# One pipeline order for self attention, cross attention and feed-forward pairs in the last stage of an eight-layer kernel

**Profiler page.** One profiled execution on the slowest core, in us unless ns is written; L12 is line 12 of the kernel. 1 busy time (PEld: TensorE's weight loads), 2 busy tenths in 40 slices (PEclk: granted clock), 3 DMA queues, 4 the chain that ended last, 5 costly groups with the idle time before them and its releaser, 6 DMA issues. The chain is left out here.

```text
span 1650.7 us, 43928 instructions
## 1 busy us (share of the span) xinstructions
PE 1350.2 (82%) x15232; PEld 1038.2 (63%) x15232; DVE 1054.8 (64%) x3243; ACT 841.4 (51%) x2219; POOL 533.2 (32%) x974
## 2 busy tenths in 40 slices
PE   5999988899499997407999599999559947788787
PEld 3677755555266665406999477787449945566566
DVE  4788847988799987723444466774612225799655
ACT  2566645767577674421222155555124426777565
POOL 3555411111111101770000464563520038832332
PEclk9999995767699998558999799999669976699698
DMA  4432310000000000115777221111113311101001
GB/s 130 145 113 107 118 58 2 2 3 2 12 23 23 22 23 21 42 52 154 206 205 206 81 57 43 44 52 56 42 57 117 115 50 43 37 23 30 1 14 39
DMA packets 104048, 106.03 MB, mean 64 GB/s; under 512 B 11712, under 2 KB 87488, under 8 KB 103744
## 3 DMA queue, kind: packets, MB, share of 16 engines
q1 hardware_dynamic: 76096, 77.46, 15.1%
q0 software_dynamic: 8192, 16.79, 3.6%
q10 hardware_dynamic: 19584, 9.44, 1.9%
HBM read 66.95 MB, written 36.70 MB: 63 GB/s over the span
## 5 line engine op out<-in xcount | busy, mean ns | idle before, releaser
L2436 ACT ACTIVATE e_silu<-e_H 128x256 f32<-128x256 f32 x120 | 42.5, 382 | 162.8 <-DVE e_y L2391 89.7
L2525 PE MATMUL e_H<-e_xT,e_w_up 128*128 128x256 f32 x480 | 111.9, 383 | 0.0
L479 ACT ACTIVATE a_PT<-a_ST 128x1024 f32<-128x1024 f32 x64 | 65.5, 1023 | 78.1 <-PE a_ST L546 78.1
L434 DVE TENSOR_REDUCE a_mx<-a_S 128x8 f32<-128x1024 f32 x64 | 78.1, 1221 | 33.1 <-PE a_S L519 32.9
L2525 PEld LDWEIGHTS e_H<-e_xT,e_w_up 128*128 128x128 f32 x480 | 89.4, 193 | 10.8
L2378 DVE TENSOR_TENSOR e_h<-e_silu,e_H 128x256 f32<-128x256 f32 x120 | 47.7, 420 | 58.0 <-ACT e_silu L2436 57.8
L519 PE MATMUL a_S<-a_qkM,a_qk 32*128 32x512 f32 x256 | 79.2, 697 | 6.1 <-DVE a_mx L434 6.1
L1419 ACT ACTIVATE a_h<-a_SO,a_w_down 128x256 f32<-128x256 f32 x128 | 50.2, 474 | 65.2 <-PE a_SO L1587 65.2
L1335 DVE COPY a_rowsT<-a_pK 128x256 f32<-128x256 f32 x32 | 13.6, 425 | 108.1 <-PE a_pK L1576 108.1
L1360 ACT ACTIVATE a_xT<-a_pQ 128x128 f32<-128x128 f32 (+1 forms) x44 | 14.3, 325 | 122.2 <-PE a_pQ L1449 88.8
L1188 POOL DMA_INDIRECT slots_in<-R,r_put x64 | 63.0, 984 | 37.3 <-DVE r_put L1305 20.0
(11 more groups left out here) (425 smaller groups left out, 4158.2 us busy)
## 6 DMA issues: line engine op xcount, KB each, us to landing
slots_in<-Y SPq DMA_DIRECT2D x32, 512.0 KB, 3.2
e_w_up<-in_f_dram SPq DMA_DIRECT2D x40, 384.0 KB, 3.2
e_w_down<-in_f_dram SPq DMA_DIRECT2D x40, 192.0 KB, 3.0
e_rows<-slots_in SPq DMA_DIRECT2D x40, 128.0 KB, 2.8
slots_out<-e_y ACTq DMA_DIRECT2D x40, 128.0 KB, 2.7
a_cV<-in_ctxT_dram SPq DMA_DIRECT2D x64, 64.0 KB, 1.8
a_rows<-slots_in SPq DMA_DIRECT2D x32, 128.0 KB, 2.1
slots_out<-a_y ACTq DMA_DIRECT2D x32, 128.0 KB, 1.9
```

The lines of the kernel that those rows point to most:

```text
L434: nc.vector.tensor_reduce(mx[:, p % 2, 2 * half:2 * half + 2], S[:, :, :].rearrange("p g (h k) -> p g h k", k=D), AX, ALU.max).then_inc(s_ ...
L479: nc.scalar.activation(PT[:, p % 2, 2 * half:2 * half + 2].rearrange("p g h k -> p g (h k)"), ST[:, :, :], ACT.Exp, scale=SCALE).then_inc( ...
L2525: i = nc.tensor.matmul(H[:, banks * p + b, CHUNK * c:CHUNK * (c + 1)], up[:, p, at:at + P], xT[:, p, :], start=True, stop=True)
```

**Timings so far.**

- time, median of 3: 1646.72 us
- time of the profiled execution: 1652.48 us
- span in the profile: 1650.7 us
- TensorE busy: 1350.2 us (82%)
- VectorE busy: 1054.8 us (64%)
- ScalarE busy: 841.4 us (51%)
- GpSimd busy: 533.2 us (32%)
- the last stage, projections of the first pair to the end: 1362.4 to 1650.7 us

**Task.**

```
x = x + _L3_xattn_ref(_layernorm(x), ctx_1024, ...)
x = x + _L3_ffn_ref(_layernorm(x), ...)

# _L3_xattn_ref, all in float32
x = layer_norm(x + self_attn(x, Wq1, Wk1, Wv1), ln1_g, ln1_b)
x = layer_norm(x + cross_attn(x, context, Wq2, Wk2, Wv2), ln2_g, ln2_b)
h = relu(x @ fc1_w + fc1_b) @ fc2_w + fc2_b
x = layer_norm(x + h, ln3_g, ln3_b)
# both attentions mask the keys from the count of nonzero scores in a sequence's first row on,
# self attention the later keys too

# _L3_ffn_ref: x_prev is x shifted by one token
r = sigmoid((mu_r * x + (1 - mu_r) * x_prev) @ W_r)
k = (mu_k * x + (1 - mu_k) * x_prev) @ W_k
out = r * (square(relu(k)) @ W_v)
```

**Patch.** One list, `tail_order`, gives the kind of each of the 48 slots: six self attention pairs, four times self and cross, six times self, cross and feed-forward, four times cross and feed-forward, two cross and six feed-forward. The steps look up the unit of their slot in it. Because attention and feed-forward now use the PSUM banks by turns, `turns` works out for each slot which use of a bank stood before it, and TensorE waits for that one. The count of a sequence's first row moves into the bank of the scores; the gates `pR` and `pK` share one bank and are signalled together. VectorE's `affine` comes after `affine_z` and `add_h`, TensorE's `product` after `scores`, and `transpose_n` last; `product` writes the bank of the attention output.

```diff
+def tail_order():
+    kinds = ["s"] * 6 + ["s", "c"] * 4 + ["s", "c", "m"] * 6 + ["c", "m"] * 4 + ["c"] * 2 + ["m"] * 6
+    seen = {k: 0 for k in "scm"}
+    order = []
+    for k in kinds:
+        order.append((k, seen[k]))
+        seen[k] += 1
+    return order
+
+def turns(n, uses):
+    taken = [(q, who(q)) for t in range(n + max(lag for lag, _ in uses)) for lag, who in uses
+             for q in [t - lag] if 0 <= q < n and who(q)]
+    return {q: before for (q, _), (_, before) in zip(taken[1:], taken)}
...
-        pL, pT, pO = [ps(n, [P, 512]) for n in ("pL", "pT", "pO")]
-        pH, pD, pN, pR, pK, pW = pQ, pV, pT, pO, pL, pS[:, 0]
+        pT, pO, pRK = [ps(n, [P, 512]) for n in ("pT", "pO", "pRK")]
+        pH, pD, pN, pW = pQ, pV, pT, pO
+        pR, pK = pRK[:, 0:2 * D], pRK[:, 2 * D:]
...
-            pipeline(pool, 3 * NU, [
+            pipeline(pool, N, [
                 (2, in_self(lambda u, p: n_in.pool_rstd(pool, u, p))), (0, in_self(gather)),
-                (L + 4, in_both(lambda u, p, i2: n_out.pool_rstd(pool, u, p))),
+                (L + 4, in_both(lambda u, p, i, cross: n_out.pool_rstd(pool, u, p))),
...
-            pipeline(dve, 3 * NU, [
-                (L + 2, in_both(nonzero)), (L + 5, in_both(lambda u, p, i2: n_out.vector_shift(dve, u, p))),
+            pipeline(dve, N, [
+                (L + 2, in_both(nonzero)),
+                (L + 5, in_both(lambda u, p, i, cross: n_out.vector_shift(dve, u, p))),
                 (2, in_self(lambda u, p: n_in.vector_shift(dve, u, p))), (L + 4, in_both(add_z)),
-                (1, in_self(add_rows)), (L + 2, in_both(softmax)), (L + 5, in_both(affine)),
-                (L + 3, in_mlp(affine_z)), (L + 2, in_mlp(lambda v, p: norm.vector_shift(dve, v, p))),
-                (L + 1, in_mlp(add_h)), (L + 6, in_mlp(finish)),
+                (1, in_self(add_rows)), (L + 2, in_both(softmax)), (L + 3, in_mlp(affine_z)), (L + 1, in_mlp(add_h)),
+                (L + 5, in_both(affine)), (L + 2, in_mlp(lambda v, p: norm.vector_shift(dve, v, p))),
+                (L + 6, in_mlp(finish)),
                 (L + 3, in_mlp(lambda v, p: last.vector_shift(dve, v, p)))], straight=True)
...
             def gates(v, p):
-                done(act, s_r, v)
+                done(act, s_k, v)
                 free(act, s_ro, v)
-                nc.scalar.activation(r[:, p, :], pR[:, 0:2 * D], ACT.Sigmoid).then_inc(s_rs, 1)
-                done(act, s_k, v)
-                nc.scalar.activation(k1[:, p, :], pK[:, 0:2 * D], ACT.Relu).then_inc(s_k1, 1)
+                nc.scalar.activation(r[:, p, :], pR, ACT.Sigmoid).then_inc(s_rs, 1)
+                nc.scalar.activation(k1[:, p, :], pK, ACT.Relu).then_inc(s_k1, 1)
...
+            turn_q = turns(N, [(L, both_use(s_qks)), (L, mlp_use(s_hs))])
+            turn_v = turns(N, [(L + 1, mlp_use(s_z)), (L, both_use(s_vs))])
+            turn_t = turns(N, [(L + 3, both_use(s_pts)), (L + 4, mlp_use(s_nts))])
+            turn_o = turns(N, [(L + 4, both_use(s_y)), (L + 6, mlp_use(s_ro))])
...
-            pipeline(pe, 3 * NU, [
-                (L + 4, in_both(product_v)), (L + 6, in_mlp(product)), (L + 5, in_mlp(mixes)), (L, transpose_x),
+            pipeline(pe, N, [
+                (L + 4, in_both(product_v)), (L + 5, in_mlp(mixes)), (L, transpose_x),
                 (L + 1, in_mlp(output)), (L + 2, in_both(first_rows)), (L + 3, in_both(transpose_p)),
-                (L + 4, in_mlp(transpose_n)), (L + 1, in_both(scores)), (L, in_both(project)),
-                (L, in_mlp(hidden))], straight=True)
+                (L + 1, in_both(scores)), (L + 6, in_mlp(product)), (L, in_both(project)),
+                (L, in_mlp(hidden)), (L + 4, in_mlp(transpose_n))], straight=True)
```

More of the change, by code:

```diff
@@ L1683, in tail_stage @@
     SCALE = 8 ** -0.5
-    L, C, M = 3, NU, 2 * NU
+    L = 3
+    order = tail_order()
+    N = len(order)
+    both = [at for at in order if at[0] != "m"]
+    nth = {at: n for n, at in enumerate(both)}
+    self_of, cross_of = [[nth[k, i] for i in range(NU)] for k in "sc"]
     with ExitStack() as ctx:
@@ L1716, in tail_stage @@
         s_h, s_hs, s_ho, s_z, s_zg, s_x = [sem(n) for n in ("h", "h_out", "h_down", "z", "z_gain", "x")]
-        s_mu, s_mix, s_nt, s_nts, s_r, s_rs, s_k, s_k1, s_k2, s_w, s_ro, s_end = [sem(n) for n in (
-            "mu", "mixed", "nt", "nt_out", "r", "r_out", "k", "k1", "k2", "w", "r_times_w", "end")]
+        s_mu, s_mix, s_nt, s_nts, s_rs, s_k, s_k1, s_k2, s_w, s_ro, s_end = [sem(n) for n in (
+            "mu", "mixed", "nt", "nt_out", "r_out", "k", "k1", "k2", "w", "r_times_w", "end")]
         combine = Combine(net, net.routing, sem)
@@ L1726, in in_self, with step, x_in @@
         def in_self(fn):
-            return lambda u, p: fn(u, p) if u < C else None
-        def in_cross(fn):
-            return lambda u, p: fn(u - C, p) if C <= u < M else None
+            return lambda q, _: fn(order[q][1], order[q][1] % 2) if order[q][0] == "s" else None
         def in_both(fn):
-            return lambda u, p: fn(u, p, "2" if u >= C else "1") if u < M else None
+            def step(q, _):
+                kind, i = order[q]
+                if kind != "m":
+                    u = nth[kind, i]
+                    fn(u, u % 2, i, kind == "c")
+            return step
         def in_mlp(fn):
-            return lambda u, p: fn(u - M, p) if u >= M else None
-        def x_in(u, t):
-            return tile_of(R, u, t) if u < C else tile_of(Y, u - C, t)
+            return lambda q, _: fn(order[q][1], order[q][1] % 2) if order[q][0] == "m" else None
+        def x_in(i, cross, t):
+            return tile_of(Y if cross else R, i, t)
         @block.sync
@@ L1747, in load_context @@
                 if v >= 2:
-                    sp.wait_ge(s_v, C + v - 1)
+                    sp.wait_ge(s_v, cross_of[v - 2] + 1)
                 sp.dma_start(cT[:, p], ctxT[:, 2 * v:2 * v + 2, :]).then_inc(s_cT[p], 16)
@@ L1791, in add_rows, with nonzero @@
                 n_in.vector_moments(dve, u, p, lambda t: tile_of(X, u, t))
-            def nonzero(u, p, i2):
+            def nonzero(u, p, i, cross):
                 done(dve, s_S, u)
@@ L1796, in nonzero, with softmax @@
                 for t in range(2):
-                    i = nc.vector.tensor_scalar(nz[:, p, t], pS[:, p, T * t:T * t + T], 0.0, 0.0,
+                    op = nc.vector.tensor_scalar(nz[:, p, t], pS[:, p, T * t:T * t + T], 0.0, 0.0,
                                                 ALU.not_equal, ALU.add, accum_out=count[:, p, t:t + 1])
-                i.then_inc(s_nz, 1)
-            def softmax(u, p, i2):
+                op.then_inc(s_nz, 1)
+            def softmax(u, p, i, cross):
                 done(dve, s_L, u)
-                if u >= C:
-                    i = nc.vector.tensor_scalar(limit[:, p], pL[:, 0:2], BIG, None, ALU.mult)
-                else:
-                    i = nc.vector.tensor_scalar(limit[:, p], pL[:, 0:2], BIG, w("causal"), ALU.mult, ALU.min)
-                i.then_inc(s_lim, 1)
+                if cross:
+                    op = nc.vector.tensor_scalar(limit[:, p], pS[:, p, 256:258], BIG, None, ALU.mult)
+                else:
+                    op = nc.vector.tensor_scalar(limit[:, p], pS[:, p, 256:258], BIG, w("causal"), ALU.mult, ALU.min)
+                op.then_inc(s_lim, 1)
                 done(dve, s_lim, u)
@@ L1810, in softmax @@
                 for t in range(2):
-                    i = nc.vector.scalar_tensor_tensor(masked[:, p, t], w("steps64"), limit[:, p, t:t + 1],
+                    op = nc.vector.scalar_tensor_tensor(masked[:, p, t], w("steps64"), limit[:, p, t:t + 1],
                                                        pS[:, p, T * t:T * t + T], ALU.add, ALU.min)
-                i.then_inc(s_mask, 1)
+                op.then_inc(s_mask, 1)
                 done(dve, s_mask, u)
@@ L1819, in softmax, with add_z @@
                                         ).then_inc(s_sub, 1)
-            def add_z(u, p, i2):
+            def add_z(u, p, i, cross):
                 done(dve, s_o, u)
@@ L1827, in add_z, with affine @@
                 for t in range(2):
-                    i = nc.vector.scalar_tensor_tensor(y[:, p, t], o2[:, t, 0:D], rden[:, p, t],
-                                                       x_in(u, t), ALU.mult, ALU.add)
-                i.then_inc(s_y, 1)
+                    op = nc.vector.scalar_tensor_tensor(y[:, p, t], o2[:, t, 0:D], rden[:, p, t],
+                                                        x_in(i, cross, t), ALU.mult, ALU.add)
+                op.then_inc(s_y, 1)
                 done(dve, s_y, u)
                 n_out.vector_moments(dve, u, p, lambda t: y[:, p, t])
-            def affine(u, p, i2):
+            def affine(u, p, i, cross):
                 done(dve, n_out.s_out, u)
-                nc.vector.tensor_tensor(y[:, p], y[:, p], w("a3_g" + i2).unsqueeze(1).broadcast_to([P, 2, D]),
```

(127 more changed lines are left out.)

10 lines of the change are left out of this document (3 added, 7 removed).

**Outcome.** Slower: a run takes 3.3% more time than it did.

The kernel got slower: 1699.93 us (median of 8 runs, 1694.47 to 1707.33) for 1645.87 us before (8 runs), a ratio of 1.0328 (95% interval 1.0308 to 1.0349), or 54 us.

What follows compares the result with a forecast made beforehand. It took VectorE's work as the floor of a mixed triple. Six triples saving 12 us and the self-cross and cross-feed-forward couples 7 more made 19 us off 1646.7: 1628 us, range 1610 to 1645.

Steps and rivals of the forecast that it cites:

- three kinds of slot have different limits: Last 290 us: gathers limit self attention, VectorE cross attention, TensorE feed-forward; 16.8 us for one pair of each kind.
- the gathers: GpSimd's four per self attention pair, about 0.97 us each, hold the pace there; in mixed triples they no longer count.
- self-cross couple: One self and one cross attention slot in turn: from 10.4 to about 9.5 us, four of them.
- the floor of a self-cross-feed-forward triple: VectorE's work in one slot of each kind, 12.6 us; triple taken as 14.8 for 16.8, six saving 12 us.
- four cross-feed-forward couples: Cross attention and feed-forward slots in turn: from 10.3 to 9.4 us each.
- its strongest rival: Engine orders and bank turns tie all engines: each of 48 slots 5.85 us, end at 1659 us; slower given 0.11.
- TensorE at 3.2 us for a self attention slot: TensorE's work in a triple: 3.2 us for each attention slot, 5.5 for feed-forward, 11.9 in all, below VectorE's 12.6.

**Why the prediction was wrong.**

It forecast 1628 us, 19 us faster; measured were 1699.93, 54 us slower than 1645.87.

**What held.** The three kinds of slot have different limits, and mixing adds no work for VectorE (207.1 us busy in the stage before, 208.7 after). Where self attention alternates with cross attention the gathers do stop holding the pace, as was forecast: GpSimd's busy time falls from 16.4 to 13.4 of 20 us. But that saved no time. A self-cross couple took 10.2 us, for 10.3 before and 9.5 forecast.

**The step that failed.** The prediction took the busiest engine's work, VectorE's 12.6 us, as the floor of a self-cross-feed-forward triple and added 2.2 us for waits, 14.8 in all for 16.8 before. Measured are 114.8 us for six triples, 19.1 each, and 64.7 us for the four cross-feed-forward couples, 16.2 each, where it had put 9.4. VectorE was busy for 9 to 13 of 20 us there. The slots aren't set by the busiest engine but by a closed chain, since every engine goes through its steps in one order and a step that waits holds all behind it (in the slot of a triple shown above TensorE stood idle 1.85 and 1.75 us that way). In the trace of the triples this chain runs through ScalarE, TensorE, VectorE and GpSimd and is back at the same step after 19.7 us. The prediction named such a coupling as its strongest rival, at 5.85 us for every slot and 1659 us in all, and put it aside because a cross slot takes 3.9 us with the same chain. But that chain holds no feed-forward steps. The rival was priced too low as well: the mixed slots took 6.4 us each in the triples and 8.1 in the couples.

The floor itself was mis-sized too. The prediction counted TensorE at 3.2 us for a self attention slot, as if at the full clock, where the profile before gives 15.4 of 20 us, or 5.0 us a slot, at a granted 0.59. In the triples TensorE was busy for 14.2 us each and VectorE for 13.0, so TensorE was the busier one, and still 5 us below the measured 19.1.

**The main cause** is feed-forward slots run in turn with attention slots, in engine orders that close longer chains of waits. When only self and cross attention alternated, feed-forward came last and one step of VectorE was put back, the kernel took 0.997 of the time before; with the same step put back and the change's own order, 1.0215, 40 us more. Three parts are told apart; each was measured beside different others, so they don't add up to 54 us exactly:

- *The place of one step.* The change put the shift of the feed-forward's norm behind `add_h` on VectorE, and `add_h` waits for the output matmuls of its slot. ScalarE's `apply_z`, which needs the shift, then waited for them as well, and so did the mixes behind it. With the old order of slots the changed kernel took 1.0266 of the time before, its feed-forward slots 8.77 us for 6.43; with that step alone ahead of `add_h` it took 0.9971, 49 us less. In the change's own order it was worth 19 us (1.0328 to 1.0215). The prediction looked at `transpose_n` and at the turns on the banks, and priced nothing of this move.
- *Table loads.* With Exp and Sigmoid in turn the trace has a load ahead of the first Exp and one at each of the 19 changes between the two: 20 loads of 1.283 us in the stage instead of 2, which the prediction left out altogether. With the sigmoid written by Tanh one load was left and the changed kernel took 1.0242 for 1.0328, 14 us; the same rewriting in the kernel before took its two loads to one and gave 0.9999. Little idle time stands beside a load in the trace of the kernel after: 0.2 us in all ahead of the ten at each of the two lines, and 0.01 or 0.02 us from the end of 18 of the 20 to the next instruction. 14 us / 18 is 0.8 us a load.
- *The rest of the mixing.* With both mended the kernel was at 1.016, 26 us above the kernel before where 19 below were forecast. By its trace 28 us are in the stretches with feed-forward and attention mixed. Taking away TensorE's largest single wait among the cross-feed-forward couples, for `add_h` at the bank that V and the feed-forward's output share, gained nothing (1.0192, an interval that overlaps that of 1.016): ScalarE's wait for `softmax` grew from 9.1 to 11.9 us and VectorE's for `apply_out` from 5.4 to 11.9. So that wait alone doesn't carry it. That a closed chain sets these slots is read from the traces; an experiment shows it only for the one step above. How this rest divides between the shared banks, the order of the steps and the clock stays open, and whether another order of steps, or more slots between them, would open the chain wasn't tried.

**A clock that followed.** TensorE was granted 0.76 over the triples and 0.69 over the cross-feed-forward couples; before, it was 0.68 in self attention, 1.00 in cross attention and 0.82 in feed-forward. The eight matmuls of one step of the mixes took 2.07 us in one feed-forward slot and 1.16 us in the next, in the kernel with the old order of slots, where a window of 20 us at 0.50 stands beside one at 0.84. TensorE's busy time in the stage rose from 226.4 to 251.4 us with the same matmuls. With matmuls inside the closed chain this lengthened it further. For the one step, with the old order of slots, the traces allow an estimate: with the matmuls at the full clock a feed-forward slot took 7.5 us with the step behind `add_h` and 5.75 us ahead of it, and on average 8.77 and 6.09. So of the 2.7 us a slot about 1.8 are the longer chain and 0.9 the lower clock. How much of the 54 us is the clock's alone wasn't separated.

**What to carry to other kernels.**

Before adding up busy time for a mixed pipeline, write each engine's order of steps for one slot and follow the waits: if a path comes back to its start once a slot, the slot takes at least as long as that path, and no idle engine helps. Look at each step that a diff moves, small ones too: a 0.14 us instruction behind the wrong wait cost 49 us with the old order of slots, and 19 us with the new one. And when kinds of work are to alternate, list their activation functions first: here Exp and Sigmoid had 2 table loads with the kinds one after the other and 20 with the kinds in turn, Exp and Tanh one.

**What the runs showed of the hardware that was not expected.**

Taking out 18 extra table loads of 1.283 us, 23 us of ScalarE's time, gave back 14 us. This fits loads that lie in part in time that ScalarE would have waited anyway; no run shows it by itself.

The clock of the same feed-forward slots hung on where one VectorE step stood: over the slots from the first to the last matmul on tile xT it was 0.66 with the step behind `add_h` and 0.87 with it ahead. Windows of the kernel with the old order of slots and the step behind `add_h` (TensorE busy first, granted clock third from the end):

```profile
1560.00:1580.00 20.00, 16.12 (x65) 12.51 (x64) 7.91 (x32) 8.07 (x23) 3.58 (x8) 0.67 0.00 1
1580.00:1600.00 20.00, 17.26 (x58) 13.60 (x58) 7.91 (x32) 7.46 (x22) 3.58 (x8) 0.50 0.08 27
1600.00:1620.00 20.00, 14.98 (x73) 11.73 (x73) 9.05 (x39) 8.07 (x23) 3.58 (x8) 0.84 0.00 1
```

and of the same kernel with the step ahead of `add_h`:

```profile
1560.00:1580.00 20.00, 17.77 (x107) 14.09 (x105) 12.65 (x54) 13.75 (x39) 6.16 (x12) 1.00 0.01 2
1580.00:1600.00 20.00, 17.02 (x104) 13.91 (x104) 14.12 (x60) 13.42 (x38) 7.33 (x14) 1.00 0.09 27
1600.00:1620.00 20.00, 17.41 (x105) 13.84 (x103) 12.71 (x56) 13.80 (x40) 7.05 (x14) 1.00 0.09 28
```

TensorE is busy 17 of 20 us in the middle row of both, but with 58 matmuls at 0.50 in one and 104 at 1.00 in the other: the busy share alone doesn't tell them apart, the granted clock and the count do. The waits of TensorE for the closed chain and the lower clock came and went together, so the 49 us of that step hold both, by the estimate above about two thirds the chain and one third the clock.
